# One shared group ahead of the three expert groups and three behind them, with gate and up weights rounded by ScalarE and clipped in the first step of the group loop

## The chip, the cores and the metric

One core of a Trainium2 chip runs the kernel. The metric is the time of the device for one execution, in microseconds (us); the figure for a kernel is the median of its runs. The engines are called TensorE (PE in the profile), VectorE (DVE), ScalarE (ACT), GpSimd (POOL) and SyncE (SP, which issues most of the DMA transfers). Each runs its own list of instructions in order, and they wait for one another on semaphores.

## What is computed

A decoder layer on x of 16 tiles x 128 rows x 256 features, float32. Three parts follow each other; each takes layer-normalised rows and adds its result to x:

```
quantise(w)  = clip(round(w * s), -1, 1) / s          s = 1 / mean(|w|)
bitlinear    = act_quant(rmsnorm(x) * nw) @ quantise(w)
mlp(x)       = bitlinear(silu(g) * u, Wd)             [g, u] = bitlinear(x, Wg)
1  mixture   x += shared_mlp(x) * sigmoid(x @ W_shared_gate)
                + sum over the top 2 of 8 experts, 192 slots each: weight * expert_mlp(x)
2  attention with a latent of 64, over the context
3  FFN of 1024, again with quantised weights
```

The change lies in part 1. Every row goes through the shared mlp; each expert has 192 slots, filled with rows that are gathered by index, so there are 8 x 192 = 1536 slots, 12 tiles of 128.

## The kernel before, in words

Part 1 is worked in groups of four tiles: four shared groups (16 tiles) and three expert groups (12 tiles of slots), seven in all. The list `groups` (L316 to L318) sets their order, and `FIRST` how many shared groups stand ahead of the experts: two, so the order is S0 S1 E0 E1 E2 S2 S3. All engines run the same loop `for n in range(NGR + 2)`, a software pipeline. In step n, `ahead` is group n+1 (its rows are multiplied by the norm's weights, L705, their scale found, L714 to L718, rounded by ScalarE, L1183, and transposed by TensorE, L1402, and ScalarE, L1191); `here` is group n (up matmuls L1453, Silu L1236, product L917, norm weight L920, greatest L925, squares L1251, and at last the sum that GpSimd raises to the power -0.5, L934 and L558); `back` is n-1 (its second quantisation, which begins on VectorE with L884 and needs GpSimd's power; L1243, L1478, L1261) and `last` is n-2 (down matmuls L1470, and VectorE moves the result out: a shared one is added to x, L950, an expert one goes to a staging tile, L953, and from there to DRAM, `expert_rows`).

Weights are made ternary in "jobs", each in three passes: VectorE multiplies by the inverse mean and adds a large constant, which rounds (`round_weights`, L747); ScalarE takes the constant off and writes bfloat16 (`less_magic`, L1223); VectorE clips to -1 and 1 (`clip_weights`, L753). Jobs 0 and 1 are the shared weights and are made ahead of the loop. Jobs 2 to 5 are the gate and up weights of the experts, two experts each, and job 6 their down weights. With `jobs_at = {0: (2, 3, 4, 5), 1: (6,)}` jobs 2 to 5 are rounded in step 0 and clipped in step 1, and job 6 is rounded in step 1 and clipped in step 2. TensorE waits for the clipped gate and up weights ahead of group `FIRST`.

Ahead of the loop GpSimd gathers the experts' rows from DRAM, 12 indirect DMAs of one tile each (L552) with one semaphore for each group of four; VectorE waits for that of an expert group, and for the broadcast norm weights of the slots (L466, L467), ahead of L705. Those 12 stand in GpSimd's list ahead of all seven powers (L558). Behind the seven powers GpSimd waits until the three expert groups have been stored (L497) and gathers their results back, tile by tile (L568); part 2 begins on VectorE when the first pair is there (L1106). SyncE issues the loads of the three FFN weights (L470, 1 MB each) right behind the broadcasts of the norm weights. ScalarE's function Silu needs a table load, which comes ahead of the first Silu; Identity needs none of its own.

The wait that VectorE has ahead of the rows of an expert group:

```
                if shared:
                    dve.wait_ge(norm_in, 32)
                else:
                    dve.wait_ge(xg_in[g], 16 * G)
                    dve.wait_ge(nslot_in, 32 * NSEG)
                normed[0] = mark(nc.vector.tensor_tensor(xn[:, b], src, nw, ALU.mult))
```

Of the kernel before, what the change touches and what calls it, by code (L numbers as in the profile page):

```python
# [17 lines left out]
ACT = mybir.ActivationFunctionType  # L18
# [14 lines left out]
def decoder_layer(  # L33
# [6 lines left out]
    E = W_gate.shape[1]  # L40
# [13 lines left out]
    SG = NT // G  # L54
# [9 lines left out]
    C_WG, C_WD, C_SG, C_SD, C_W = 0, E, 2 * E, 2 * E + 1, 2 * E + 2  # L64
    NCOL = 2 * E + 5

    with ExitStack() as stack:
        def sb(name, shape, dt=F32):
            return stack.enter_context(nc.sbuf_tensor(name, shape, dt))

        def sem(name):
            return stack.enter_context(nc.semaphore(name))
# [3 lines left out]
        class Region:  # L76
# [5 lines left out]
            def take(self, shape, dt=F32):  # L82
# [10 lines left out]
                if len(shape) == 2:  # L93
# [26 lines left out]
        magic = sb("magic", [P, 2])  # L120
# [51 lines left out]
        wg_f = raw_region.take([P, E, KH, 2 * I])  # L172
# [15 lines left out]
        winv = sb("winv", [P, NCOL])  # L188
# [20 lines left out]
        tst_act = sb("tst_act", [P, 2])  # L209
        act_chain = sem("act_chain")  # L210
# [71 lines left out]
            sem(n) for n in ("mask_ready", "count_ps", "onehot_ready", "table_ps", "spread_ready", "slot_ps",  # L282
                             "slot_ready", "choice_ready"))

        wsum_done, wtot_ps, wmean_done, wm_done, wi_done, wq_done, wscale_done = (sem(n) for n in (
            "wsum_done", "wtot_ps", "wmean_done", "wm_done", "wi_done", "wq_done", "wscale_done"))

        (e_f1, e_qm, e_tps, e_qT, e_up, e_sg, e_h, e_sq, e_v, e_r, e_f2, e_hm, e_t2, e_hT, e_dn, e_out) = (
            sem(n) for n in ("e_f1", "e_qm", "e_tps", "e_qT", "e_up", "e_sg", "e_h", "e_sq", "e_v", "e_r", "e_f2",
# [23 lines left out]
        out_done = [sem("out_even"), sem("out_odd")]  # L313


        FIRST = SG // 2  # L316
        groups = ([("shared", g) for g in range(FIRST)] + [("expert", g) for g in range(XG)]
                  + [("shared", g) for g in range(FIRST, SG)])  # L318
        NGR = len(groups)
# [94 lines left out]
        def flat(ap, names):  # L414
            return ap.rearrange(f"p {names} -> p ({names})")
# [8 lines left out]
        for i in range(3):  # L424
            jobs.append(([(w_f[:, i, :], C_W + i)], w_f[:, i, :], w_q[:, i, :]))

        jobs_at = {0: (2, 3, 4, 5), 1: (6,)}

        FFN_ABS_AT = {0: 0, 1: 1, 2: 2}
        FFN_JOB_AT = {4: MOE_JOBS, 5: MOE_JOBS + 1, 6: MOE_JOBS + 2}  # L430
# [9 lines left out]
        def _(sp):  # L440
# [38 lines left out]

            sp.wait_ge(e_h, FIRST + XG)  # L480
            sp.dma_start(g_bias[:, :], g_b.rearrange("(a n) -> a n", a=1).to_broadcast([P, L])).then_inc(aw_in, 16)
# [13 lines left out]
            for g in range(XG):  # L495
                sp.wait_ge(e_out, G * (FIRST + g + 1))
                sp.dma_start(y_dram[g * G * P:(g + 1) * G * P, :].rearrange("(t p) h -> p t h", p=P),  # L497
# [118 lines left out]
        def _(dve):  # L616
# [24 lines left out]
            for dst, how in ((own_expert, "q (e h) -> q e h"), (own_row, "q (t r) -> q r t"),  # L641
                             (own_tile, "q (t r) -> q t r")):
                n = {"h": DH} if "h" in how else {"r": RT}
# [100 lines left out]
            def round_weights(m):  # L744
                parts, _raw, _whole = jobs[m]
                for src, c in parts:
                    ins = nc.vector.tensor_scalar(src, src, winv[:, c:c + 1], MAGIC, ALU.mult, ALU.add)  # L747
                ins.then_inc(wm_done, 1)

            def clip_weights(m):  # L750
                _parts, _raw, whole = jobs[m]
                dve.wait_ge(wi_done, m + 1)
                nc.vector.tensor_scalar(whole, whole, -1.0, 1.0, ALU.max, ALU.min).then_inc(wq_done, 1)  # L753
# [31 lines left out]
            flat = "p e j -> p (e j)"  # L785
# [16 lines left out]
            for half in range(2):  # L802
                tiles = slice(half * NT // 2, (half + 1) * NT // 2)
                n = NT // 2 * E
# [73 lines left out]
            for n in range(NGR + 2):  # L878
# [42 lines left out]
                if here is not None:  # L921
# [1 line left out]
                    u = m2[:, b]  # L923
                    dve.wait_ge(e_h, here + 1)
                    mark(nc.vector.tensor_reduce(u[:, 3, :], hn[:, b], AX.X, ALU.max, apply_absolute_value=True))  # L925
                for m in jobs_at.get(n, ()):
                    round_weights(m)
                if here is not None:
                    _shared, _g, _tiles, b = group_parts(here)
                    u = m2[:, b]  # L930
# [2 lines left out]
                    link(nc.vector.tensor_tensor(u[:, 0, :], u[:, 9, :], m1[:, b, 6, :], ALU.mult))  # L933
                    nc.vector.tensor_scalar(u[:, 1, :], u[:, 0, :], 1.0 / I, BIT_EPS, ALU.mult,  # L934
                                            ALU.add).then_inc(e_v, 1)
                for m in jobs_at.get(n - 1, ()):
                    clip_weights(m)
                if last is not None:

                    shared, g, tiles, b = group_parts(last)  # L940
# [2 lines left out]
                    for t in range(G):  # L943
# [3 lines left out]
                        scale = m2[:, b, 8, t:t + 1]  # L947
# [108 lines left out]
            for p in range(-1, NP + 2):  # L1056
# [80 lines left out]
                if back is not None:  # L1137

                    m = tstat[:, back % 2]
# [4 lines left out]
                if back is not None:  # L1144
                    m = tstat[:, back % 2]
# [24 lines left out]
        def _(act):  # L1170
# [24 lines left out]
            for c in range(SG):  # L1195
                act.wait_ge(mean_done, c + 1)
                for j in range(c * G, c * G + G):
                    nc.scalar.activation(rows[:, j, 0:H], x_sb[:, j, :], ACT.Identity,
                                         bias=mean_off[:, j:j + 1]).then_inc(xc_done, 1)
# [19 lines left out]
            def less_magic(m):  # L1219

                _parts, raw, whole = jobs[m]
                act.wait_ge(wm_done, m + 1)
                nc.scalar.activation(whole, raw, ACT.Identity, bias=magic[:, 1:2]).then_inc(wi_done, 1)  # L1223

            less_magic(0)
            less_magic(1)
            for n in range(NGR + 2):
                ahead, here, back, _last = groups_at(n)
                begun = list(jobs_at.get(n, ()))
                if here is not None:  # L1230
                    b = here % 2
                    act.wait_ge(e_up, here + 1)
                    act.wait_ge(e_f1, 2 * here + 2)
                    free(act, e_h, here - 1)
                    for t in range(G):
                        nc.scalar.activation(sg[:, b, t, :], bank[0][:, t * I:(t + 1) * I], ACT.Silu,  # L1236
                                             scale=m1[:, b, 5, t:t + 1]).then_inc(e_sg, 1)
                if back is not None:
                    b = back % 2
                    act.wait_ge(e_f2, back + 1)  # L1240
                    free(act, e_t2, back - 1)
                    for t in range(G):
                        nc.scalar.activation(hm[:, b, t, :], hn[:, b, t, :], ACT.Identity, bias=magic[:, 0:1],  # L1243
                                             scale=m2[:, b, 10, t:t + 1]).then_inc(e_hm, 1)
                if ahead is not None:
                    whole_rows(ahead)
                if here is not None:
                    b = here % 2
                    act.wait_ge(e_h, here + 1)
                    for t in range(G):  # L1250
                        nc.scalar.activation(sq_out[:, b, t, :], hh[:, b, t, :], ACT.Square,  # L1251
                                             accum_out=m2[:, b, 9, t:t + 1]).then_inc(e_sq, 1)
                if ahead is not None:
                    rows_transposed(ahead)
                if begun:
                    less_magic(begun.pop(0))
                if back is not None:
                    b = back % 2
                    act.wait_ge(e_t2, back + 1)
                    free(act, e_dn, 2 * (back - 1))  # L1260
                    nc.scalar.activation(hT[:, b].rearrange("p t i -> p (t i)"), bank[6][:, :], ACT.Identity,  # L1261
                                         bias=magic[:, 1:2]).then_inc(e_hT, 1)
                for m in begun:
                    less_magic(m)
# [53 lines left out]
            for p in range(-1, NP + 2):  # L1318
# [4 lines left out]
                if here is not None:  # L1323
# [4 lines left out]
                                         bias=abias[:, 0:1]).then_inc(a_thsb, 1)  # L1328
                    nc.scalar.activation(ph_sb[:, :], bank[0][:, H:2 * H], ACT.Identity,
                                         bias=abias[:, 1:2]).then_inc(a_phsb, 1)  # L1330
# [28 lines left out]
                if ahead is not None:  # L1359
                    act.wait_ge(a_nmr, ahead + 1)  # L1360
                    free(act, a_g, ahead - 1)
                    for b in range(2):
                        v = bvar[:, ahead % 2, b]
                        ins = nc.scalar.activation(xln[:, ahead % 2, b, :], x_sb[:, ahead * 2 + b, :], ACT.Identity,
                                                   bias=v[:, 2:3], scale=v[:, 1:2])
# [4 lines left out]
        def _(pe):  # L1370
# [66 lines left out]
            for n in range(NGR + 2):  # L1437
                ahead, here, back, last = groups_at(n)
                if here is not None:
                    if here == 0:  # L1440
                        pe.wait_ge(wq_done, 1)
                    if here == FIRST:
                        pe.wait_ge(wq_done, MOE_JOBS - 1)
# [15 lines left out]
                if last is not None:  # L1459
                    if last == 0:  # L1460
                        pe.wait_ge(wq_done, 2)
                    if last == FIRST:
                        pe.wait_ge(wq_done, MOE_JOBS)
# [183 lines left out]
```

## Time and profile before

| what | value |
|---|---|
| median of 3 runs | 352.52 us |
| the three runs | 352.03, 352.52, 353.59 us |
| span of the profiled execution, first to last instruction | 352.8 us |
| own time of the profiled execution | its span is all that is recorded; it is 0.3 us over the median |
| VectorE busy | 271.5 us (77%) |
| ScalarE busy | 231.7 us (66%) |
| TensorE busy | 215.1 us (61%) |
| GpSimd busy | 100.7 us (29%) |
| group loop on VectorE | 49.8 to 125.1 us |

The busy shares are averages over parts with different limits. The time of this change has to be read where it is made: in the first steps of the group loop, and at the end of that loop, where part 2 begins.

### The profile page before, as it was taken

The page shows a single profiled execution, that of the slowest core. Times are in us where ns is not written, and L with a number is a line of the kernel's source. Part 1 is how long each engine was busy: PE and PEld are TensorE (multiplying, and loading weights), DVE is VectorE, ACT ScalarE, POOL GpSimd, SP SyncE. Part 2 cuts the span into 40 slices and gives each one's busy share as a digit, 9 for nine tenths or more (in the row PEclk, how much of TensorE's full clock was granted, in tenths as well). Part 3 has the DMA queues.
Part 4 walks back from the last instruction along what each step waited for, and adds up shares of the span by engine and source line. Part 5 has one row for each costly group of instructions (what it writes and reads, how often), then busy time and mean ns, then how long its engine had stood idle before and what let it go on. Part 6 is the DMA issues. An engine that isn't in the chain of part 4 may idle for free. (4 is left out here: it accounts for less than half of the span.)

```text
span 352.8 us, 4703 instructions
## 1 busy us (share of the span) xinstructions
PE 215.1 (61%) x1080; PEld 128.2 (36%) x1088; DVE 271.5 (77%) x908; ACT 231.7 (66%) x504; POOL 100.7 (29%) x126
## 2 busy tenths in 40 slices
PE   1941424234568516788688699485767766667654
PEld 1210323123445104555355346232243444444432
DVE  4668996798886645678988996646788989998971
ACT  3549539697887605657456574222797899997982
POOL 4520057211111276766546202101111211111110
PEclk9985565566666555569876866555698899998995
DMA  6999779400024132453345000000000000000000
GB/s 192 355 349 268 145 136 389 129 0 0 1 70 153 59 104 77 94 84 70 72 70 85 4 3 0 0 1 2 0 16 15 32 15 15 30 15 30 16 30 30
DMA packets 24772, 27.82 MB, mean 79 GB/s; under 512 B 3888, under 2 KB 21808, under 8 KB 24752
## 3 DMA queue, kind: packets, MB, share of 16 engines
q1 hardware_dynamic: 22640, 21.81, 21.4%
q0 software_dynamic: 2112, 5.79, 8.6%
q8 instruction: 7, 0.11, 0.1%
q14 instruction: 13, 0.11, 0.1%
HBM read 21.79 MB, written 5.80 MB: 78 GB/s over the span
## 5 line engine op out<-in xcount | busy, mean ns | idle before, releaser
L1493 PE MATMUL bank<-row_region,work_region 128*128 128x512 bf16 x120 | 37.8, 471 | 13.3 <-ACT work_region L1311 13.1
L568 POOL DMA_INDIRECT raw_region<-expert_rows,tok_slot x32 | 31.2, 976 | 16.6 <-issue 8.5
L1402 PE MATMUL bank<-ident,work_region 128*128 128x128 f32 x56 | 15.2, 448 | 33.0 <-ACT work_region L1183 33.0
L1279 ACT ACTIVATE work_region<-bank,work_region 128x512 f32<-128x512 f32 x32 | 21.9, 687 | 14.6 <-PE bank L1493 12.0
L585 POOL TENSOR_TENSOR work_region<-work_region,minus_half 128x1 f32<-128x1 f32 x16 | 8.7, 543 | 72.0 <-DVE work_region L1046 72.0
L1513 PE MATMUL bank<-ident,work_region 128*128 128x128 f32 x128 | 18.4, 289 | 17.0 <-ACT work_region L1297 17.0
L972 DVE TENSOR_TENSOR work_region<-bank,work_region 128x512 f32<-128x512 f32 x32 | 22.0, 688 | 4.6 <-ACT work_region L1279 4.5
L1493 PEld LDWEIGHTS bank<-row_region,work_region 128*128 128x128 bf16 x128 | 13.4, 115 | 32.0 <-issue 20.7
L1356 ACT ACTIVATE work_region<-bank,work_region 128x256 f32<-128x256 f32 x32 | 14.7, 473 | 12.0 <-DVE work_region L1135 12.0
L1513 PEld LDWEIGHTS bank<-ident,work_region 128*128 128x128 f32 x128 | 14.4, 146 | 22.1 <-ACT work_region L1297 22.1
L1402 PEld LDWEIGHTS bank<-ident,work_region 128*128 128x128 f32 x56 | 8.1, 203 | 38.7 <-ACT work_region L1183 38.7
L1287 ACT ACTIVATE work_region<-bank,magic 128x512 bf16<-128x512 f32 x32 | 20.1, 681 | 2.2 <-PE bank L1513 2.1
L558 POOL TENSOR_TENSOR m<-m,minus_half 128x4 f32<-128x4 f32 x7 | 7.7, 1107 | 47.7 <-DVE m L934 47.7
L552 POOL DMA_INDIRECT work_region<-centred_rows,slot_tok x12 | 12.4, 1031 | 29.8 <-DVE slot_tok L846 26.4
L1297 ACT ACTIVATE work_region<-work_region,magic 128x1024 f32<-128x1024 f32 x16 | 19.7, 1230 | 0.6 <-DVE work_region L1010 0.6
L1040 DVE TENSOR_REDUCE work_region<-work_region 128x1 f32<-128x1024 f32 x16 | 19.5, 1220 | 0.5
L1335 ACT ACTIVATE work_region<-bank 128x512 f32<-128x512 f32 x16 | 9.6, 598 | 15.3 <-PE bank L1565 15.2
L1506 PE MATMUL bank<-row_region,work_region 128*128 128x256 bf16 x128 | 18.0, 287 | 2.7 <-ACT work_region L1287 2.7
L581 POOL TENSOR_TENSOR work_region<-work_region,minus_half 128x1 f32<-128x1 f32 x16 | 9.3, 578 | 36.3 <-DVE work_region L998 36.3
L1183 ACT ACTIVATE work_region<-work_region,magic,m 128x256 f32<-128x256 f32 x28 | 14.5, 590 | 6.4 <-DVE m L718 6.3
L1306 ACT ACTIVATE work_region<-work_region 128x1024 bf16<-128x1024 f32 x16 | 16.8, 1051 | 0.8
L1106 DVE SCALAR_TENSOR_TENSOR x_sb<-raw_region,tok_w,x_sb 128x256 f32<-128x256 f32 x32 | 13.3, 475 | 4.8 <-POOLq L576 3.9
(249 smaller groups left out, 654.2 us busy)
## 6 DMA issues: line engine op xcount, KB each, us to landing
digit_region<-in_L_ffn_w_dram SPq DMA_DIRECT2D x3, 1024.0 KB, 11.9
centred_rows<-row_region SPq DMA_DIRECT2D x1, 2080.0 KB, 16.3
x_sb<-in_x_dram SPq DMA_DIRECT2D x4, 512.0 KB, 7.3
digit_region<-in_x_by_feature_dram SPq DMA_DIRECT2D x4, 512.0 KB, 8.3
raw_region<-in_L_attn_Wg_dram SPq DMA_DIRECT2D x1, 2048.0 KB, 13.8
work_region<-in_ctx_dram SPq DMA_DIRECT2D x8, 256.0 KB, 2.8
out_dram<-work_region SPq DMA_DIRECT2D x16, 128.0 KB, 1.7
expert_rows<-raw_region SPq DMA_DIRECT2D x3, 512.0 KB, 3.3
```

Of the source, the lines that this page charges most:

```text
L568: nc.gpsimd.indirect_dma_start(yg[:, k, j, :], None, y_dram, bass.IndirectOffsetOnAxis(ap=tok_slot[:, k, j:j + 1], axis=0)).then_inc(yg_in ...
L972: nc.vector.tensor_tensor(fh[:, q, i * HALF:(i + 1) * HALF], bank[2 * i + 1][:, :], fsg[:, i, :], ALU.mult).then_inc(f_h, 1)
L1040: nc.vector.tensor_reduce(u[:, 1:2], fh[:, q, :], AX.X, ALU.max, apply_absolute_value=True).then_inc(f_amax, 1)
L1279: nc.scalar.activation(fsg[:, i, :], bank[2 * i][:, :], ACT.Silu, scale=fx[:, q, 5:6]).then_inc(f_sg, 1)
L1287: nc.scalar.activation(fhT[:, i * HALF:(i + 1) * HALF], bank[5 + i][:, :], ACT.Identity, bias=magic[:, 1:2]).then_inc(f_hT, 1)
L1297: nc.scalar.activation(fhm[:, :], fh[:, r, :], ACT.Identity, bias=magic[:, 0:1], scale=fu[:, r, 8:9]).then_inc(f_hm, 1)
L1306: nc.scalar.activation(fsq[:, q, :], fh[:, q, :], ACT.Square, accum_out=fu[:, q, 0:1]).then_inc(f_sq, 1)
L1356: nc.scalar.activation(p_sb[:, here % 2, b, c, :], bank[2 + b][:, c * H:(c + 1) * H], ACT.Exp, bias=nmax[:, b, c:c + 1], accum_out=rsum[:, ...
L1402: ins = nc.tensor.transpose(bank[4 + t // 2][:, c:c + P], qm[:, n % 2, t, k * P:(k + 1) * P], ident[:, :])
L1493: ins = nc.tensor.matmul(bank[2 * i + u][:, :], fqT[:, q, k, :], up_q[u][:, k, i * HALF:(i + 1) * HALF], start=(k == 0), stop=(k == KH - 1))
L1506: ins = nc.tensor.matmul(bank[7][:, 0:H], fhT[:, k * P:(k + 1) * P], down_q[:, k, :], start=(k == 0), stop=(k == FK - 1))
L1513: ins = nc.tensor.transpose(bank[5 + k // 4][:, (k % 4) * P:(k % 4 + 1) * P], fhm[:, k * P:(k + 1) * P], ident[:, :])
```

## The change

`FIRST` becomes 1, so the order of groups is S0 E0 E1 E2 S1 S2 S3. The first pass over the gate and up weights moves from VectorE (eight instructions of L747 in step 0) to ScalarE: eight activations ahead of the loop, in place, behind an early Silu of one element. ScalarE's second pass (`less_magic` of jobs 2 to 5) stays in step 0, and VectorE's clips of these jobs move from step 1 to the end of step 0. The down weights (job 6) are rounded in step 0 and clipped in step 1, while `less_magic` of job 6 stays in step 1. The semaphore counts follow.

```
-        FIRST = SG // 2
+        FIRST = 1
...
-        jobs_at = {0: (2, 3, 4, 5), 1: (6,)}
+        GATE_UP_JOBS, DOWN_JOB = (2, 3, 4, 5), 6
+
+        def rounded(m):
+
+            return m + 1 if m < GATE_UP_JOBS[0] else m + 1 - len(GATE_UP_JOBS)
...
-                for m in jobs_at.get(n, ()):
-                    round_weights(m)
+                if n == 0:
+                    round_weights(DOWN_JOB)
...
-                for m in jobs_at.get(n - 1, ()):
-                    clip_weights(m)
+                if n == 0:
+                    for m in GATE_UP_JOBS:
+                        clip_weights(m)
+                if n == 1:
+                    clip_weights(DOWN_JOB)
...
-                act.wait_ge(wm_done, m + 1)
+                if m in GATE_UP_JOBS:
+                    act.wait_ge(wr_done, 2 * (m - GATE_UP_JOBS[0]) + 2)
+                else:
+                    act.wait_ge(wm_done, rounded(m))
...
             less_magic(1)
+            nc.scalar.activation(tst_act[:, 1:2], magic[:, 0:1], ACT.Silu, scale=0.0).then_inc(act_chain, 1)
+            for e in range(E):
+                gate_up = flat(wg_f[:, e], "k n")
+                nc.scalar.activation(gate_up, gate_up, ACT.Identity, bias=magic[:, 0:1],
+                                     scale=winv[:, C_WG + e:C_WG + e + 1]).then_inc(wr_done, 1)
             for n in range(NGR + 2):
                 ahead, here, back, _last = groups_at(n)
-                begun = list(jobs_at.get(n, ()))
+                begun = list({0: GATE_UP_JOBS, 1: (DOWN_JOB,)}.get(n, ()))
```

## Rows read from the trace of the kernel before

**Rows 1.** Busy time by stretch (us, instructions), then TensorE clock, DMA share, GB/s.

```profile
49.80:63.60 13.80, 4.89 (x33) 3.36 (x30) 8.80 (x22) 11.99 (x27) 11.02 (x11) 0.50 1.01 314
63.60:125.10 61.50, 31.53 (x196) 20.41 (x196) 51.14 (x160) 48.03 (x136) 8.97 (x9) 0.64 0.17 51
```

**Rows 2.** Timeline of GpSimd: start us, length us, instruction, idle before it.

```profile
50.74 1.10 POOL L552 DMA_INDIRECT work_region<-centred_rows,slot_tok  x1 [0.30 <-issue]
...
57.48 1.28 POOL L552 DMA_INDIRECT work_region<-centred_rows,slot_tok  x1 [0.30 <-issue]
...
62.52 1.05 POOL L558 TENSOR_TENSOR m<-m,minus_half 128x4 f32<-128x4 f32 x1
```

**Rows 3.** Timeline of VectorE in steps 0 and 1, and the first of step 2.

```profile
49.81 1.22 DVE L705 TENSOR_TENSOR work_region<-row_region,sng_b 128x1024 f32<-128x1024 f32 x1
...
52.93 0.16 DVE L718 SCALAR_TENSOR_TENSOR m<-m,tsc 128x4 f32<-128x4 f32 x1
...
55.39 3.25 DVE L747 TENSOR_SCALAR raw_region<-raw_region,winv 128x512 f32<-128x512 f32 x8
...
63.61 0.16 DVE L884 TENSOR_TENSOR m<-m 128x4 f32<-128x4 f32 x1 [4.69 <-POOL m L558]
...
69.92 2.18 DVE L747 TENSOR_SCALAR raw_region<-raw_region,winv 128x256 f32<-128x256 f32 x8
...
72.28 1.42 DVE L753 TENSOR_SCALAR wg_q<-wg_q 128x1024 bf16<-128x1024 bf16 x4
73.78 0.16 DVE L884 TENSOR_TENSOR m<-m 128x4 f32<-128x4 f32 x1
```

**Rows 4.** Timeline of ScalarE ahead of the loop and in step 0.

```profile
44.16 0.49 ACT L1223 ACTIVATE swd_q<-swd_f,magic 128x256 bf16<-128x256 f32 x1
49.98 1.28 ACT L1236 ACT_TABLE_LOAD   x1 [5.33 <-DVE m L732]
51.27 1.14 ACT L1236 ACTIVATE work_region<-bank,m 128x128 f32<-128x128 f32 x4
...
57.42 4.26 ACT L1223 ACTIVATE wg_q<-raw_region,magic 128x1024 bf16<-128x1024 f32 x4
```

**Rows 5.** A group of ScalarE by shape, whole span: busy us, mean ns, idle.

```profile
L1297 ACT ACTIVATE work_region<-work_region,magic 128x1024 f32<-128x1024 f32 x16 | 19.7, 1230 | 0.6 <-DVE work_region L1010 0.6
```

**Rows 6.** The DMA that GpSimd issued between 50.6 and 51 us: us to landing.

```profile
work_region<-centred_rows,slot_tok POOLq DMA_INDIRECT x1, 6.9
```

**Rows 7.** Landing of all gathers of L552, then of all of L568.

```profile
DMA to landing us min/median/max: 3.8/6.3/7.8
DMA to landing us min/median/max: 2.7/3.7/5.2
```

**Rows 8.** Timeline of SyncE's queue: the loads of the FFN weights.

```profile
48.59 1.46 SPq L470 DMA_DIRECT2D digit_region<-in_L_ffn_w_dram  x3
```

**Rows 9.** Timeline of ScalarE in steps 1 and 3.

```profile
72.13 2.00 ACT L1223 ACTIVATE wd_q<-raw_region,magic 128x2048 bf16<-128x2048 f32 x1
...
90.71 1.24 ACT L1191 ACTIVATE work_region<-bank,magic 128x512 bf16<-128x512 f32 x2
```

**Rows 10.** Timeline of VectorE: a clip in step 2, the first of steps 3 and 4.

```profile
81.44 0.69 DVE L753 TENSOR_SCALAR wd_q<-wd_q 128x2048 bf16<-128x2048 bf16 x1
...
83.62 0.15 DVE L884 TENSOR_TENSOR m<-m 128x4 f32<-128x4 f32 x1
...
92.69 0.15 DVE L884 TENSOR_TENSOR m<-m 128x4 f32<-128x4 f32 x1
```

**Rows 11.** Timeline of GpSimd: the last power, the first gather of results.

```profile
116.94 1.01 POOL L558 TENSOR_TENSOR m<-m,minus_half 128x4 f32<-128x4 f32 x1 [6.51 <-DVE m L934]
122.22 1.03 POOL L568 DMA_INDIRECT raw_region<-expert_rows,tok_slot  x1 [4.27 <-DMA expert_rows<-raw_region]
```

**Rows 12.** Timeline of VectorE: the loop's last instructions, part 2's first.

```profile
124.82 0.29 DVE L958 MEMSET work_region<- 64x64 f32 x2
...
129.02 1.67 DVE L1106 SCALAR_TENSOR_TENSOR x_sb<-raw_region,tok_w,x_sb 128x256 f32<-128x256 f32 x4 [3.90 <-POOLq L576]
```

More of the change, by code:

```diff
@@ L283, in decoder_layer @@
                              "slot_ready", "choice_ready"))
-        wsum_done, wtot_ps, wmean_done, wm_done, wi_done, wq_done, wscale_done = (sem(n) for n in (
-            "wsum_done", "wtot_ps", "wmean_done", "wm_done", "wi_done", "wq_done", "wscale_done"))
+        wsum_done, wtot_ps, wmean_done, wm_done, wi_done, wq_done, wscale_done, wr_done = (sem(n) for n in (
+            "wsum_done", "wtot_ps", "wmean_done", "wm_done", "wi_done", "wq_done", "wscale_done", "wr_done"))
         (e_f1, e_qm, e_tps, e_qT, e_up, e_sg, e_h, e_sq, e_v, e_r, e_f2, e_hm, e_t2, e_hT, e_dn, e_out) = (
```

## The prediction, as it was made before the result was known

> **What bounds the kernel now.** I read the page first, then the busy time by stretch, then the timelines of the engines across the group loop, then the waits. The loop holds VectorE for 51.14 of its 61.50 us from step 1 on, and ScalarE for 48.03 [rows 1]; a step of the steady kind, as step 3, lasts 92.69 - 83.62 = 9.07 us [rows 10]. In these steps VectorE and ScalarE pace each other (ScalarE's squares close VectorE's step). Two places in the loop are different, and they are the ones that the change touches.
>
> At the head, step 0 is bounded by GpSimd: its twelve gathers stand ahead of its first power, which starts at 62.52 only [rows 2], and VectorE stands idle 4.69 us for it [rows 3]. VectorE's eight roundings, 3.25 us [rows 3], lie ahead of that wait, so they are covered work already. ScalarE has a gap of 5.33 us ahead of its table load [rows 4].
>
> At the tail, the last power ends at 117.95, but the gathers of the results begin at 122.22, as they wait for the store of the third expert group [rows 11]. VectorE ends the loop at 124.82 + 0.29 = 125.11 and starts part 2 at 129.02, idle 3.90 us [rows 12].
>
> **The change part by part. The tail.** With three groups behind the experts, the third expert group is moved out in step 5 and not in step 6, one step of 9 us earlier, against a store and wait of about 4.3 us behind the last power [rows 11]. So the store is over in time and the gathers follow the last power at once, 4.27 us less. What is late next is VectorE itself. From the last power's end to the pair's arrival there were, behind the gathers' start, 129.02 - 122.22 = 6.80 us [rows 11, 12]; by this the pair is there 117.95 + 6.80 = 124.75 on the old clock, and VectorE is free at 125.11. The whole idle time of 3.90 us is gained, and nothing beyond it.
>
> **The head, ScalarE.** Its eight roundings begin behind 44.16 + 0.49 [rows 4], the table load of 1.28, which only moves there, and the one-element Silu (at most 0.49, the row of 256 elements [rows 4]). One activation of 512 columns with a scale of its own and float32 out isn't in the trace; it lies between 0.49 (256 columns [rows 4]) and 1.23 (1024 columns of the same kind [rows 5]), so eight cost 3.9 to 9.8 us. I take 0.75 each, 6.0. They end at about 52.4 (50.3 to 56.3), and the first Silu slips from 51.27 [rows 4] by about 1 us. That costs nothing, as VectorE doesn't reach the product that needs it before 61 (below). Without that cover it would be 1 us.
>
> **The head, the wait.** `ahead` in step 0 is now E0 and not S1. Its rows come by the first four gathers. The fourth is issued at 50.74 [rows 2] and takes 6.9 us to land [rows 6], which is 57.64. VectorE reaches L705 at 49.81 [rows 3] and now stands there until 57.7, 7.9 us. Behind it in VectorE's list stand the scale of these rows (for which ScalarE and TensorE wait), the product of S0 and all its chain, and the clips. The first scale was ready at 52.93 + 0.16 = 53.09 [rows 3] and is ready at 61.0.
>
> **The head, the clips.** ScalarE's rows, squares and transposes, and then `less_magic` of jobs 2 to 5, follow that scale without a gap; from it to the end of the last of the four there were 57.42 + 4.26 - 53.09 = 8.6 us [rows 3, 4]. So 69.6. VectorE meanwhile has its product, the rounding of job 6 (2.18 [rows 3], moved here from step 1) and the last sums, done by about 66, and GpSimd's power, no longer late, is done by 67. The clips are now at the end of this step, so VectorE waits for ScalarE; the last clip adds 1.42/4 = 0.36 [rows 3], and step 1 starts at 70.0 in place of 63.61 [rows 3]: 6.4 us late.
>
> **Step 1.** TensorE's up matmuls start behind the last clip, and their Silu is done well ahead of VectorE's product, some 4.3 us into the step. I take step 3 for a template: ScalarE ends its last transposed rows at 90.71 + 1.24, which is 8.3 us behind VectorE's start at 83.62 [rows 9, 10]. Then comes `less_magic` of job 6, 2.00 [rows 9], and the clip of it, which now stands in the same step, 0.69 [rows 10]. 70.0 + 8.3 + 2.0 + 0.7 = 81.0, against 73.78 [rows 3]: 7.2 us late. Step 2 is then a plain one of 9.1 us and ends at 90.1, against 83.62 [rows 10], for the clip of job 6 is gone from it. 6.5 us late; I see nothing that gives more back in steps 3 to 8, whose groups are the same in another order and cost the same.
>
> **The sum.** Head 6.5 late, tail 3.9 gained: part 2 starts 2.6 us later. GpSimd's gathers for the later pairs are only 6.5 - 4.3 = 2.2 late, so they hold up nothing. Parts 2 and 3 carry no time that is tied to the clock on the wall, so the end moves by the same 2.6. The profiled execution's span of 352.8 becomes 355.4. It lies 0.3 over the median of 352.52, so the median becomes 355.1, 0.7% slower.
>
> **A rule weighed against the trace.** The fourth gather's 6.9 us [rows 6] stands against 3.8 for the quickest of the twelve and 2.7 for the quickest of the later gathers [rows 7]; the DMA engines are busy for the whole of step 0 [rows 1], with three loads of 1 MB issued from 48.59 on [rows 8]. The Trainium skill ("DMA: Bandwidth & Descriptors", Anatomy of one DMA) fits a DMA from GpSimd as 2.0 us plus its bytes by 436 GB/s; for 128 rows of 1,040 bytes that is an estimate of 2.3 us, and the sum would come out 2.0 us faster than before instead of 2.6 slower. Its section Queues, rings and completion order says that each DMA engine takes packets from its queues in turn, which speaks for the longer time here, as both queues are full.
>
> A second rule bears on the same gathers. The one at 57.48 took 1.28 us, where its neighbours take about 0.95, and it runs beside VectorE's roundings [rows 2, 3]. The Trainium skill ("SBUF — State Buffer", Who interferes with whom) has VectorE's two-port modes, which tensor_scalar can use, lock GpSimd out for the whole instruction; by it the roundings that leave VectorE give GpSimd's queue about 0.3 us per gather back. That would be a gain where the gathers bound the step, and it is worth nothing here, since the first four are issued ahead of the roundings.
>
> **The rivals.** (1) The gathers land sooner. Every us that the fourth lands earlier is one us less at the end. At the 3.8 of the quickest of its kind [rows 7] it lands at 54.5, 3.1 earlier, and the time is 352.0, no change; at the 2.7 of a free queue [rows 7] it lands at 53.4, 4.2 earlier, and the time is 350.9. This is the case on the other side: it decides for faster by over 0.5% from a landing at about 53.3. For it speaks only that the load is shared between queues and may differ by execution; against it that the same loads are issued at the same time as before, and that nothing of the change touches them. 6% for faster, 12% for no change.
>
> (2) The tail isn't gained: if the gathers of results land as late as the slowest of them, 5.2 against 2.7 [rows 7], the pair comes 2.5 us later, VectorE waits 2.1 us, and the time is 357.2. For it: GpSimd's queue is now packed closer there. Against: there is less traffic, not more, at that moment. 10%.
>
> (3) The head costs more: ScalarE falls behind for good, as its step 1 holds `less_magic` of 2.0 with VectorE waiting for it, and the Silu of step 2 is late by up to 1 us; 356.1. 10%.
>
> (4) Step 0's stall is swallowed by the 4.69 that VectorE waited there already [rows 3], with the three-group tail in full: that leaves 6.5 - 4.7 - 3.9, a time of 350.4. Against it: the two waits lie on one line and the 4.69 are already in the difference of 70.0 and 63.61. 4%.
>
> **How the numbers follow.** The forecast has 58%, rivals as above 42%. The predicted time is 355.1. What a measurement of this kernel can tell from no change is about 0.5%, 1.8 us. The range takes the landing up to 2.1 us sooner, and rivals 2 and 3: 353.0 to 357.2. Slower by over 0.5% needs more than 354.3: most of the forecast's mass and rivals 2 and 3, 70%. Within 0.5%: 20%, rival 1's middle and the forecast with errors of 1 us in its favour. Faster by over 0.5%: 10%, rivals 1 and 4.
>
> **What the profile after would show.** L705 in step 0 preceded by about 7.9 us of idle time, released by the DMA of the gathered rows, at 57 to 58; L884 of step 1 at about 70 with next to no wait for GpSimd; waits of L753 for ScalarE's L1223 in step 0 (over 3 us in all) and in step 1 (about 2 to 3 us); GpSimd's first L568 right behind its last power, at about 124.5; L1106 at about 131.6 with less than 0.5 us of idle time in place of 3.90. The prediction would be wrong if the gathered rows land at another time than 57.6, if a step behind step 1 isn't 9.07 us, or if parts 2 and 3 don't keep their length within 1 us, as with another TensorE clock.

## The result, and the profile after

The changed kernel takes 356.72 us (median of 18 runs), the kernel before, in runs beside it, 353.48 us (18 runs). The ratio is 1.0101 with a 95% interval of 1.0075 to 1.0127: 3.6 us slower, between 2.7 and 4.5. The ratio leaves out the runs that lie more than 1.5% above the fastest of their kernel, so it isn't the quotient of the two medians, which are 3.2 us apart. The forecast was slower, 355.1 us within 353.0 to 357.2.

The profiled execution spans 355.6 us; the same execution's time was 357.3, so 1.7 us lie outside the span. The busy time by stretch in the changed kernel, step 0 and then steps 1 to 8 (the last three columns are TensorE's granted clock, the DMA share and GB/s):

```profile
50.20:71.00 20.80, 3.04 (x17) 1.76 (x14) 9.51 (x27) 11.57 (x25) 10.38 (x11) 0.50 0.76 235
71.00:132.80 61.80, 34.49 (x212) 22.77 (x212) 48.02 (x150) 48.70 (x140) 11.78 (x12) 0.67 0.16 51
```

Against [rows 1] the whole loss stands in the first row: step 0 takes 20.8 us and not 13.8, with VectorE busy for 9.51 of them. Steps 1 to 8 last as long as before, though VectorE has 3.1 us less to do in them.

Where step 0 goes, in VectorE's timeline (start, length, instruction, idle time before it and what ended it), which answers to [rows 3, 10]:

```profile
58.65 1.28 DVE L709 TENSOR_TENSOR work_region<-work_region 128x1024 f32<-128x1024 f32 x1 [8.34 <-DMA work_region<-centred_rows,slot_tok]
...
70.62 0.43 DVE L757 TENSOR_SCALAR wg_q<-wg_q 128x1024 bf16<-128x1024 bf16 x1 [0.61 <-ACT wg_q L1233]
70.96 0.16 DVE L888 TENSOR_TENSOR m<-m 128x4 f32<-128x4 f32 x1
...
79.14 0.16 DVE L937 TENSOR_TENSOR m<-m 128x4 f32<-128x4 f32 x1 [1.82 <-ACT work_region L1266]
...
82.17 0.69 DVE L757 TENSOR_SCALAR wd_q<-wd_q 128x2048 bf16<-128x2048 bf16 x1 [2.67 <-ACT wd_q L1233]
82.78 0.15 DVE L888 TENSOR_TENSOR m<-m 128x4 f32<-128x4 f32 x1
...
91.86 0.15 DVE L888 TENSOR_TENSOR m<-m 128x4 f32<-128x4 f32 x1
```

Three waits are new. VectorE stands 8.34 us for the gathered rows of E0, then four times for ScalarE's second pass over the gate and up weights (0.61 ahead of the last clip), and in step 1 2.67 us for that pass over the down weights. Step 1 starts 7.35 us later than before, step 2 9.00 later, step 3 8.24 later.

ScalarE's timeline of the same stretch, which answers to [rows 4, 9]:

```profile
46.48 5.73 ACT L1240 ACTIVATE raw_region<-raw_region,magic,winv 128x512 f32<-128x512 f32 x8
52.12 1.11 ACT L1251 ACTIVATE work_region<-bank,m 128x128 f32<-128x128 f32 x4
...
66.33 4.26 ACT L1233 ACTIVATE wg_q<-raw_region,magic 128x1024 bf16<-128x1024 f32 x4
73.30 1.14 ACT L1251 ACTIVATE work_region<-bank,m 128x128 f32<-128x128 f32 x4 [2.71 <-PE bank L1468]
```

The eight roundings take 5.73 us, 0.72 each, nearly all of it in time in which ScalarE had stood idle. What it does then is the matter of experiment 5: behind the Silu that ends at 53.2 it stands idle until the gathered rows have been scaled, at 62.04, and only behind them does it make the second pass, for which the clips wait.

GpSimd's timeline, which answers to [rows 2, 11]:

```profile
51.16 0.95 POOL L556 DMA_INDIRECT work_region<-centred_rows,slot_tok  x1 [0.30 <-issue]
...
61.18 0.95 POOL L556 DMA_INDIRECT work_region<-centred_rows,slot_tok  x1 [0.30 <-issue]
66.78 1.19 POOL L562 TENSOR_TENSOR m<-m,minus_half 128x4 f32<-128x4 f32 x1 [4.65 <-DVE m L938]
...
124.36 1.01 POOL L562 TENSOR_TENSOR m<-m,minus_half 128x4 f32<-128x4 f32 x1 [5.34 <-DVE m L938]
125.54 1.03 POOL L572 DMA_INDIRECT raw_region<-expert_rows,tok_slot  x1 [0.17 <-issue]
```

The power of step 0 waits for VectorE now, not for the gathers. At the tail the gathers follow the last power after 0.17 us, where there were 4.27 [rows 11]. And VectorE at the end of the loop, which answers to [rows 12]:

```profile
132.46 0.29 DVE L965 MEMSET work_region<- 64x64 f32 x2
132.78 1.67 DVE L1113 SCALAR_TENSOR_TENSOR x_sb<-raw_region,tok_w,x_sb 128x256 f32<-128x256 f32 x4
```

The idle time of 3.90 us is gone. Part 2 starts at 132.78 in place of 129.02, 3.8 us later, which is the measured difference. The two spans differ by 2.8 only, as parts 2 and 3 took 222.8 us in this execution and 223.8 in that of before; experiment 7 is about this scatter.

### The profile page after: what moved, and what is told of

It is laid out like the page before. It is cut to its first block and busy times, and to the rows that moved or that the text cites. A ratio compares the mean times of both kernels' runs of the same rounds, so it can differ in the third digit from the quotient of the medians.

```text
span 355.6 us, 4705 instructions
## 1 busy us (share of the span) xinstructions
PE 212.7 (60%) x1080; PEld 126.7 (36%) x1088; DVE 269.6 (76%) x900; ACT 237.0 (67%) x513; POOL 99.4 (28%) x126
## 3 DMA queue, kind: packets, MB, share of 16 engines
q1 hardware_dynamic: 22640, 21.81, 20.8%
## 5 line engine op out<-in xcount | busy, mean ns | idle before, releaser
L1508 PEld LDWEIGHTS bank<-row_region,work_region 128*128 128x128 bf16 x128 | 13.3, 114 | 31.8 <-issue 20.9
L1190 ACT ACTIVATE work_region<-work_region,magic,m 128x256 f32<-128x256 f32 x28 | 14.5, 593 | 13.8 <-DVE m L722 13.7
L556 POOL DMA_INDIRECT work_region<-centred_rows,slot_tok x12 | 11.6, 965 | 29.8 <-DVE slot_tok L850 26.4
L1521 PEld LDWEIGHTS bank<-row_region,work_region 128*128 128x128 bf16 x128 | 13.2, 104 | 9.3 <-ACT work_region L1302 3.4
```

The costliest lines, as they stand in the source:

```text
L1508: ins = nc.tensor.matmul(bank[2 * i + u][:, :], fqT[:, q, k, :], up_q[u][:, k, i * HALF:(i + 1) * HALF], start=(k == 0), stop=(k == KH - 1))
L1521: ins = nc.tensor.matmul(bank[7][:, 0:H], fhT[:, k * P:(k + 1) * P], down_q[:, k, :], start=(k == 0), stop=(k == FK - 1))
```

## The experiments

Part 2's start on VectorE is the sharpest reading of each kernel, as it isn't touched by the scatter of parts 2 and 3. Of the kernels profiled twice it repeated within 0.1 us in experiments 6 and 7 and within 0.3 in experiment 8; TensorE's clock within the loop still moves it by some tenths (experiment 7). The part ahead of the loop differs between executions by up to 0.8 us, so the column takes the time from the issue of the first gather to part 2's start, less that of the kernel before (129.02 - 46.78 = 82.24).

| kernel | ratio to before, 95% interval | part 2's start less first gather, against before |
|---|---|---|
| the change | 1.0101 (1.0075 to 1.0127) | +3.4 us |
| 1 VectorE rounds | 1.0144 (1.0092 to 1.0197) | +3.0 |
| 2 old order | 0.9957 (0.9909 to 1.0006) | -0.6 |
| 3 down clip late | 1.0103 (1.0051 to 1.0155) | +2.2 |
| 4 FFN loads late | 0.9964 (0.9922 to 1.0006) | -0.9 |
| 5 second pass early | 1.0021 (0.9986 to 1.0056) | 0.0 |
| 6 all of 3, 4, 5 | 0.9856 (0.9804 to 0.9909), again 0.9840 (0.9788 to 0.9893) | -4.4, again -4.4 |
| 7 before, loads late | 0.9931 (0.9886 to 0.9977), again 1.0019 (0.9975 to 1.0064) | -0.4, again -0.4 |
| 8 as 6, old order | 0.9888 (0.9843 to 0.9934), again 0.9917 (0.9862 to 0.9972) | -1.7, again -1.4 |
| 9 as 6, one group behind | 1.0029 (0.9987 to 1.0071) | +0.3 |

**Experiment 1: the roundings given back to VectorE.**

```
             ahead_up(0)
+            for m in GATE_UP_JOBS:
+                round_weights(m)
...
-            for e in range(E):
-                gate_up = flat(wg_f[:, e], "k n")
-                nc.scalar.activation(gate_up, gate_up, ACT.Identity, bias=magic[:, 0:1], ...
```

> The changed kernel with its eight roundings given back to VectorE, just ahead of the loop; the order S0 E0 E1 E2 S1 S2 S3 and the clips in step 0 stay. Theory (the gathered rows bound step 0, so who rounds is worth nothing): VectorE rounds for about 3.3 us inside the 8.3 us in which it stands idle for the rows, its wait shrinks to about 5, L709's row starts at the same 58 to 59 us, and the time is that of the changed kernel, 3.6 us over before (within 0.5). Rival (ScalarE's early rounding is what helps or harms the step): the time differs from the changed kernel by 2 to 3 us.

VectorE in this kernel:

```profile
49.89 3.25 DVE L751 TENSOR_SCALAR raw_region<-raw_region,winv 128x512 f32<-128x512 f32 x8
58.46 1.23 DVE L709 TENSOR_TENSOR work_region<-work_region 128x1024 f32<-128x1024 f32 x1 [5.33 <-DMA work_region<-centred_rows,slot_tok]
```

The 3.25 us of rounding disappear in the wait, which shrinks by as much, and part 2 starts at about the place of the changed kernel (-0.3). By the times the expectation was missed: the ratio, 1.0144, is 5.1 us over before, where 3.6 within 0.5 was expected. Its interval overlaps that of the change, and the trace shows no place for a loss. By the trace, which engine rounds is worth nothing in this order.

**Experiment 2: the old order, the rest of the change kept.**

```
-        FIRST = 1
+        FIRST = 2
```

> The changed kernel with the old order S0 S1 E0 E1 E2 S2 S3; ScalarE's early roundings and the clips of gate and up in step 0, of the down weights in step 1, stay. Theory (the new order alone brings the wait for gathered rows and the gain at the tail): no wait for the rows in step 0; step 1 starts at about 63 us, bound by GpSimd's power behind its gathers as before; step 1 then lasts about 11 us with VectorE waiting for ScalarE's pass over the down weights; VectorE's idle time ahead of part 2 is again about 3.9 us; in all 0.4 us under before, no change that can be told. Rival (the early clips and roundings are themselves the cause of the loss): 2 us or more over before.

VectorE at the start of step 1 and of part 2:

```profile
63.87 0.16 DVE L888 TENSOR_TENSOR m<-m 128x4 f32<-128x4 f32 x1 [0.93 <-POOL m L562]
...
129.14 1.67 DVE L1113 SCALAR_TENSOR_TENSOR x_sb<-raw_region,tok_w,x_sb 128x256 f32<-128x256 f32 x4 [3.88 <-POOLq L580]
```

No wait for rows, step 1 at 63.87, and the idle time ahead of part 2 is back at 3.88. The moved roundings and clips by themselves cost nothing and bring little; the new order brings the head's loss and the tail's gain.

**Experiment 3: the clip of the down weights back in step 2.**

```
-                if n == 1:
+                if n == 2:
                     clip_weights(DOWN_JOB)
```

> The changed kernel with the clip of the down weights moved from step 1 to step 2, where it stood before. Theory A (ScalarE is what holds steps 1 and 2, VectorE's 2.67 us of wait for it only shows that): ScalarE has 1.4 us of slack there, the clip's own 0.6 us comes back in step 2, so the time falls by about 0.8 us against the changed kernel, to 2.8 over before. Theory B (VectorE's wait is a loss of its own): the time falls by the whole 2.7 us, to 0.9 over before.

VectorE at the start of steps 2 and 3, and ScalarE between:

```profile
80.18 0.16 DVE L888 TENSOR_TENSOR m<-m 128x4 f32<-128x4 f32 x1 [1.12 <-POOL m L562]
...
90.44 0.15 DVE L888 TENSOR_TENSOR m<-m 128x4 f32<-128x4 f32 x1
```

```profile
81.57 0.70 ACT L1276 ACTIVATE work_region<-bank,magic 128x512 bf16<-128x512 f32 x1
82.14 1.14 ACT L1251 ACTIVATE work_region<-bank,m 128x128 f32<-128x128 f32 x4
83.14 1.68 ACT L1258 ACTIVATE work_region<-work_region,magic,m 128x128 f32<-128x128 f32 x4
```

VectorE's wait of 2.67 us is gone and step 2 starts sooner, but it lasts 10.26 us in place of 9.08 (82.78 to 91.86): ScalarE runs without a gap from the Silu of step 1 at 72.86 to 89.10, and VectorE waits for it a little later. 1.1 us of the 2.67 are left at part 2's start. Theory A holds. The ratio alone, 1.0103, can't tell it.

**Experiment 4: the FFN loads behind the first four gathers.**

```
             sp.wait_ge(table_ps, 1)
+            sp.wait_ge(xg_in[0], 16 * G)
             for i, w in enumerate((w1T, w2T, w3T)):
```

> The changed kernel with the three 1 MB loads of the FFN weights held back until the first four gathers have landed. Theory (the gathers land late because they share the DMA engines with these loads, and each us of landing is a us of the end): the fourth gather lands 3.8 us behind its issue, not 7.3, VectorE's wait ahead of L709's row ends at about 55 in place of 58.65, and the time falls by 3.5 us, to that of before. Rival (the gathers are slow of themselves, as GpSimd makes their descriptors or as twelve stand behind each other): landing stays at 6 to 7 us and the time stays 3.6 over before.

The fourth gather of this kernel, issued at 50.92, with its us to landing; and the first of E0's rows on VectorE:

```profile
work_region<-centred_rows,slot_tok POOLq DMA_INDIRECT x1, 3.3
```

```profile
54.24 1.23 DVE L710 TENSOR_TENSOR work_region<-work_region 128x1024 f32<-128x1024 f32 x1 [4.15 <-DMA work_region<-centred_rows,slot_tok]
```

In the changed kernel the fourth, issued at 51.16, landed like this:

```profile
work_region<-centred_rows,slot_tok POOLq DMA_INDIRECT x1, 7.5
```

SyncE's loads are what made the gathers late: without them in the way the fourth lands 4.2 us sooner, and part 2's start moves by 4.3 (from +3.4 to -0.9). Each us of landing is a us of part 2's start. The small loads of part 2's weights and biases stand behind the three of 1 MB in SyncE's list and moved with them, so this experiment doesn't tell the two apart; by their size it is the three of 1 MB, which is argued and not shown. The Trainium skill ("DMA: Bandwidth & Descriptors", Queues, rings and completion order) says that a DMA engine takes packets from its queues in turn; that the gather lands sooner with no loads queued beside it agrees with it, though no run shows the single packets. The fit of the Trainium skill ("DMA: Bandwidth & Descriptors", Anatomy of one DMA), 2.0 us plus the bytes by 436 GB/s, is an estimate of 2.3 us here. No row reached that: the fourth took 3.3 us with the loads away and 7.5 with them in the way, and the quickest gather of any kind 2.7 [rows 7].

**Experiment 5: ScalarE's second pass in its idle time.**

```
+                if n == 0:
+                    for m in begun:
+                        less_magic(m)
+                    begun = []
                 if back is not None:
                     b = back % 2
                     act.wait_ge(e_f2, back + 1)
```

> The changed kernel with ScalarE's second pass over the gate and up weights (less_magic of jobs 2 to 5, 4.3 us) moved ahead of its activations on the gathered rows in step 0, into the time in which ScalarE stands idle for them. Theory (of the 7.35 us by which step 1 starts late, the last part is ScalarE's second pass, for which the clips wait): the clips follow the last sums of step 0 without a wait, step 1 starts 2.8 us earlier than the 70.96 us of the changed kernel, part 2 at about 130.0 in place of 132.8, and the time is 0.8 us over before. Rival (the late rows set step 1's start whatever the clips do, by ScalarE's list being full in step 1): the time stays 3 us or more over before.

VectorE at the start of steps 1 and 2, and of part 2:

```profile
67.99 0.16 DVE L888 TENSOR_TENSOR m<-m 128x4 f32<-128x4 f32 x1
...
79.64 0.15 DVE L888 TENSOR_TENSOR m<-m 128x4 f32<-128x4 f32 x1
...
129.39 1.68 DVE L1113 SCALAR_TENSOR_TENSOR x_sb<-raw_region,tok_w,x_sb 128x256 f32<-128x256 f32 x4
```

Step 1 starts 2.97 us earlier than in the changed kernel and part 2 3.4 earlier, though the wait for the rows is the same (8.30). This alone takes the loss away. So 3 of the 7.35 us by which step 1 was late were not the rows but the order of ScalarE's list.

**Experiment 6: 3, 4 and 5 together.** The three edits above in the changed kernel, run twice.

> The changed kernel with the loads of the FFN weights behind the first four gathers, ScalarE's second pass over gate and up moved into its idle time of step 0, and the clip of the down weights in step 2. Theory (head and tail add up, and the head's loss is wholly in these waits): step 3 starts at 83 to 84 us as before, part 2 starts at 124.6 to 125.5 in place of 129.0 with next to no idle time ahead of it, and the time is 3.5 to 4 us (about 1.1%) under before. Rival (the wait for the gathered rows costs something in any place, as GpSimd's twelve gathers still bound step 0's end): 1 us under before or less.

> The kernel of e6_all_three once more, beside the same kernel in the old order on one chip: the traces have part 2 start 3.2 us apart, but the times were 1.2 us apart, with wide intervals. Theory (part 2's start decides): 2.5 to 3.5 us under the old order. Rival (parts 2 and 3 give part of it back): 1 us.

VectorE in the second run:

```profile
54.11 1.23 DVE L710 TENSOR_TENSOR work_region<-work_region 128x1024 f32<-128x1024 f32 x1 [3.84 <-DMA work_region<-centred_rows,slot_tok]
...
124.99 1.67 DVE L1114 SCALAR_TENSOR_TENSOR x_sb<-raw_region,tok_w,x_sb 128x256 f32<-128x256 f32 x4
```

Part 2 starts 4.4 us earlier than before, and the time is 1.5% under before, in both runs (348.08 and 348.57 us). This version beats both kernels. Alone the three edits moved part 2's start by 1.1, 4.3 and 3.4 us, which is 8.8; together they give 7.8. VectorE still waits 3.84 us for the rows, but the wait now lies within what GpSimd's twelve gathers cost the step before: its first power starts at 62.16 in the first run, against 62.52 [rows 2].

**Experiment 7: before, with the loads late,** as in experiment 4, run twice.

> The kernel before with the loads of the FFN weights behind the first four gathers, and nothing else. Theory (in the old order nobody waits for the gathered rows, so their landing is worth nothing): the first gathers land 3.5 us behind their issue, step 1 starts at 63.6 as before, part 2 at 129.0, and the time is that of before. Rival (holding these loads back is a gain of its own, in either order): 2 us or more under before.

> The kernel of e7_before_loads_late once more. It came out at 0.993 of before, while its trace has part 2 start only 0.4 us earlier. Theory (that was the scatter of the runs, as TensorE's clock in parts 2 and 3 differs by execution): within 0.4% of before. Rival (a gain of its own): 0.993 again.

Part 2's start is 0.4 us earlier in both. None of it comes from the head: from the first gather to step 1 there are 16.83 us in the kernel before and in both traces here. The times were 0.9931 and 1.0019, with intervals that barely meet; the medians of all twelve runs order the two sets the other way round, 0.5 and 1.7 us under before. Parts 2 and 3 in two stretches, 110 us from part 2's start and the 108 behind them, in the kernel before and in the second run here (the third column from the right is the granted clock):

```profile
129.02:239.02 110.00, 82.56 (x371) 50.45 (x372) 83.64 (x251) 57.17 (x134) 46.76 (x52) 0.67 0.26 48
239.02:347.02 108.00, 72.73 (x395) 43.02 (x402) 90.68 (x334) 87.83 (x140) 17.28 (x31) 0.88 0.06 19
```

```profile
128.87:238.87 110.00, 77.25 (x373) 47.63 (x374) 85.20 (x252) 58.43 (x137) 46.87 (x52) 0.72 0.28 48
238.87:346.87 108.00, 72.35 (x401) 43.28 (x408) 89.57 (x334) 87.34 (x139) 17.26 (x31) 0.90 0.06 19
```

Parts 2 and 3 took 223.8 and 220.0 us, with mean clocks of 0.732 and 0.752 over the whole span. The loads that the edit moves are issued by 55.6, long before them. The late loads are worth nothing that can be told in the old order, where nobody waits for the first gathers, and 0.9931 was scatter. A single ratio of this kernel is uncertain by more than its interval says.

**Experiments 8 and 9: the tail by itself.** The kernel of experiment 6 in the old order (twice), and with one shared group behind the experts.

```
-        FIRST = 1
+        FIRST = 2        (experiment 9: 3)
```

> The kernel of e6_all_three with the order S0 S1 E0 E1 E2 S2 S3. Theory (with the head's waits gone, what is left of the new order is the tail, 3.9 us): the loop ends at about the same time as in e6_all_three, within 0.7 us, but VectorE stands idle about 3.9 us ahead of part 2, which starts at about 128.5, and the time is 0.5 us under before, 3 to 4 us over e6_all_three. Rival (the tail's gain comes from the loop being shorter, not from the wait): the same time as e6_all_three within 1 us.

> The kernel of e8_all_three_old_order once more. Theory: part 2 starts 1.1 us earlier than before, so 0.997 of before. Rival (late loads of the FFN weights give a gain in parts 2 and 3): 0.989 again.

> The kernel of e6_all_three with the order S0 S1 S2 E0 E1 E2 S3, one shared group behind the experts. Theory (VectorE's idle time ahead of part 2 is the store and gather of the last expert group, less the work that stands behind it: 0 us with three groups behind, 3.9 with two): the last expert group is moved out in step 7, about 2.9 us later than in the old order, so part 2 starts at about 130.8 with 6.8 us of idle time ahead of it, and the time is about 0.8% over that of the same kernel with two groups behind. Rival (that idle time is set by GpSimd's queue, not by the store): 3.9 us again.

VectorE at the start of part 2, in the second run of experiment 8 and in experiment 9:

```profile
127.93 1.67 DVE L1114 SCALAR_TENSOR_TENSOR x_sb<-raw_region,tok_w,x_sb 128x256 f32<-128x256 f32 x4 [3.88 <-POOLq L581]
```

```profile
130.04 1.67 DVE L1114 SCALAR_TENSOR_TENSOR x_sb<-raw_region,tok_w,x_sb 128x256 f32<-128x256 f32 x4 [6.49 <-POOLq L581]
```

With three, two and one groups behind the experts, VectorE stands idle 0, 3.88 and 6.49 us ahead of part 2. The tail's gain is the wait for the last expert group's store and gather, as the prediction had it. Net of the loop, which ends 0.8 us earlier in the old order, the new order is worth 3.0 us at part 2's start once the head is mended, and the ratios of the second set of runs say as much (0.9840 against 0.9917, 2.7 us). Those of the first set say only 1.1 us (0.9856 against 0.9888), with intervals that overlap. Experiment 9's start came 1.7 us behind the old order's and not 2.9, as its loop ended 0.9 us sooner; its time lies 1.1% over by the ratios (2.5 us by the medians of all runs), more than that start explains. Nor is an earlier start by 1.4 to 1.7 us all that the two ratios of experiment 8 show (4.0 and 2.9 us); the interval of the second reaches it, that of the first doesn't. What is left there stays open; experiment 7 shows how far two ratios of one kernel can differ.

## Why the prediction was right, and what was off

- **The direction and its mechanism.** The head's loss and the tail's gain are both where the prediction put them, and the wait for the gathered rows is the largest cost: it was expected at 7.9 us and to end at 57.7, and was 8.34 and ended at 58.65.
- **From the landed rows to step 1** the prediction had 70.0 - 57.7 = 12.3 us; the trace has 70.96 - 58.65 = 12.31. The 0.96 us by which step 1 came later than forecast are all ahead of it: the first gather left 0.41 us later in this execution, and the fourth took 7.5 and not 6.9 us.
- **The step that failed is step 1's length,** taken as 11.0 us from a steady step plus the pass and the clip, and measured as 11.82. The prediction looked at VectorE's product only, for which the Silu was in time. But the Silu came at 73.30, 2.3 us into the step, as TensorE's up matmuls waited for the last clip and then ran slower than they had: the same 20 matmuls took 1.38 us in the kernel before, and 2.15 now. In the two windows around them (before, then after; the granted clock is the third column from the right) it was 0.88, mostly the level of 2.4 GHz, and 0.50, which is 1.2 GHz:

```profile
73.70:75.20 1.50, 1.38 (x20) 0.94 (x20) 1.41 (x4) 1.03 (x3) 0.04 (x1) 0.88 0.00 0
```

```profile
71.10:73.30 2.20, 2.15 (x20) 1.52 (x20) 2.13 (x9) 0.01 (x1) 0.00 (x0) 0.50 0.01 4
```

  TensorE had been idle 2.37 us ahead of them before and 6.25 after, but that isn't what decides: in the second run of experiment 7, the old order with the same 2.37 us of idle time, they took 2.15 us too, and likewise in its first run and in every trace of the new order. The kernel before, in its trace, and that run:

```profile
73.76 1.38 PE L1453 MATMUL bank<-wg_q,work_region 128*128 128x128 bf16 x20 [2.37 <-DVE wg_q L753]
```

```profile
73.98 2.15 PE L1454 MATMUL bank<-wg_q,work_region 128*128 128x128 bf16 x20 [2.37 <-DVE wg_q L754]
```

  So the 1.38 of before is the exception, and that the change slowed the matmuls is not shown. Behind the late Silu all of ScalarE's list slid by 0.9 us, its squares closed VectorE's step after a wait of 1.82 in place of 0.96, and the pass over the down weights with its clip came as much later. Of the 0.9 about 0.8 is the slower matmuls (2.15 - 1.38, an estimate from these rows), and the rest that they had to wait for the clip. Rival 3 of the prediction, with 10%, had a price of this size, 1 us, but another Silu: that of step 2, which in fact came at 82.59, ahead of its step. Nor did ScalarE stay behind for good: step 2 lasted 9.08 us, as forecast.
- **Steps 3 to 8** gave back 0.6 us (40.89 against 41.49 us), which the prediction had as nothing. In the two traces of experiment 7, in the old order, they took 40.5 us, and step 2 took 10.4 where the trace before has 9.84. So a loss or gain of 0.6 us in these steps is within what executions of nearly the same kernel differ by, and its cause stays open.
- **The clips of step 0** waited 2.64 us in all (0.81 and three times 0.61), where over 3 was expected: VectorE's last sums were done at 66.7 and not at 66.
- **The roundings** cost nothing, as expected; they took 5.73 us, between the bounds of 3.9 and 9.8 and next to the value taken, 6.0.
- **The tail** gave the whole 3.90 us, as forecast, and GpSimd's gathers began at 125.54, about 1 us behind the forecast of 124.5, as all the loop was.
- **The sum.** Part 2's start was forecast 2.6 us later and was 3.8 later: +0.96 at the landing, +0.8 in step 1, -0.6 in the later steps. The measured loss of 3.6 us agrees with 3.8 and lies 1.0 over the forecast, which is just outside its interval of 2.7 to 4.5. The predicted span of 355.4 against 355.6 is closer only because parts 2 and 3 were 1.0 us shorter in that execution. The predicted median was 1.6 us low: 1.0 is that the three runs of before had a median 1 us below that of eighteen, and 0.6 that the medians lie 3.2 apart and not 2.6. The 0.3 us by which the profiled execution was said to lie over the median sets a span against a time. In every run of the changed kernel the span is about 1.7 us shorter than the time, so by this estimate the execution profiled before took some 354.5 us, 2.0 over the median of three. The difference of 2.6 doesn't hang on it.
- **Rival 1** was no fancy: experiment 4 shows that an earlier landing is worth about what it said, us for us; it only needs the loads out of the way. Rivals 2 and 4 did not happen.

The prediction did not look for the cheap cure, though the terms were all there: the 8.6 us from the first scale to the end of ScalarE's second pass held 4.3 us of work that had nothing to wait for once ScalarE did the first pass itself.

## What to carry to other kernels

When groups of work change places, look at what each needs and when it lands, not at what it costs: here moving a group one step ahead exposed a gather that had always landed late and had never been waited for. A loss and a gain of one edit can have separate cures; find the waits behind the loss before giving up the gain (here 1% slower became 1.5% faster by three edits of a few lines). And a wait seen on one engine (2.67 us of VectorE) is worth only what the engine it waits for can give back (1.1 us).

## What the runs showed of the hardware

- In the changed kernel GpSimd's gathers took 0.95 us each, but for the first with 1.16, and also beside VectorE's work from 58.65 on; in the kernel before, the two beside VectorE's roundings took 1.27 (at 55.90; the prediction had this neighbour at 0.95 too) and 1.28 (at 57.48) [rows 2, 3], and in experiment 1 the two beside them 1.25 and 1.19. From the start of the first to the end of the twelfth there were 15.7 us before and 14.9 after. The Trainium skill ("SBUF — State Buffer", Who interferes with whom) has VectorE's two-port modes and GpSimd shut each other out for a whole instruction; the trace agrees in direction, with 0.3 us more for such a gather. In experiments 1, 3, 4, 5 and 6 one gather at the start of VectorE's work on the gathered rows took 1.2 to 2.0 us; no run separates the cause. None of this moved the start of part 2 in the changed kernel, where the power waits for VectorE. In the old order, where the gathers bound step 0, step 1 came 16.33 us behind the first gather with the roundings off VectorE (experiment 2) and 16.83 with them on it.
- The fourth gather of 128 rows landed after 3.3 us beside light traffic and after 7.5 with three loads of 1 MB (and small ones behind them) in the queues.
- The same 20 matmuls behind the same 2.37 us of idle TensorE took 1.38 us at a granted clock of 0.88 in one execution and 2.15 at 0.50 in another (the kernel before, and experiment 7).
- The same kernel, in two sets of runs against the kernel before, gave ratios 0.9% apart (experiment 7). Traces tell apart differences of half a us that 12 runs can't.
